# Attention weights loaded behind x's first row tile, and their column sums placed behind the turning of rows

## The chip, the cores and the metric

The kernel runs on 8 cores of one Trainium2 chip. Two cores share one of four batches: both compute keys and values of what they need of the sequence, and each returns half of the rows. Time is device microseconds of the slowest core. Each core has five engines that take their instructions in order and meet through semaphores: PE (TensorE, matmuls and transposes), DVE (VectorE), ACT (ScalarE), POOL (GpSimd) and SP (SyncE, here only transfers). SP, ACT and POOL can issue transfers between HBM and the core's memory.

## The reference

With x of shape [4, 2048, 256], `xn = layernorm(x)` and 16 heads of 16 channels:

```python
qk = xn @ W_attn;  q, k = split(qk);  v = xn
y  = softmax(q k^T / 4, causal) v                      # first attention
e  = v[1:] - y[:-1]
qa = -leaky_relu(-q[1:] / 4, 0.02);  ka = sigmoid(0.02 * (xn[:-1] @ W_k2) / 4)
y2 = tril(qa ka^T) e                                   # second, without softmax
xr, xk = mixes of xn and xn shifted by one row, by mu_r and mu_k
out = x + (y + y2) @ W_proj + sigmoid(xr @ W_r^T) * (relu(xk @ W_k^T)^2 @ W_v^T)
```

## The kernel before

A first stage (`project_stage`) works through x in four chunks of 512 rows, each of four row tiles of 128. For a chunk, DVE takes the mean and variance of each tile (`statistics`), the reciprocal deviation together with a root on ACT (`deviation`), and normalises the four tiles to `xn` (`normalise`). PE turns each [128, 256] tile into [channels, rows] with the identity (`turn_rows`, 8 transposes into banks 0 and 1), ACT copies the banks to `xnt` (`copy_rows`), and PE multiplies by `w_attn` (`q_and_k`, four groups into banks 2 to 5, each of two contractions; a float32 matmul shows as two instructions, so a chunk has 16). ACT writes the high float16 half of each group (`halves`), DVE the low half, and SP stores both to HBM. PE then turns the feed-forward weights (`turn_weights`), makes the second keys' projection (`k_two`, with `w_k2`, banks 6 and 7) and turns the rows of the next chunk. Chunks 2 and 3 also do the feed-forward gate. The attention stage follows, from about 65 us to the end, and is not touched.

The float16 halves need a scale that keeps them in range. It comes from the weights: ACT squares the two [128, 512] parts of `w_attn` into `wsq`, PE multiplies them by a matrix of ones into bank 7 (`weight_norms`, four matmul instructions), and DVE takes maxima of the sums and makes the scale (`half_scales`), with one root on ACT in between. ACT's `halves(0)` waits for the scale.

The order of work on each engine is written out in the code. What matters for the change, in the order of issue before it: on **PE**, `weight_norms`, `turn_rows(0)`, then the loop over chunks; on **ACT**, one root on a constant, the transfers of `w_attn` (512 KB), `w_k2` (256 KB) and `hidden` (0.5 KB: one number for each partition, which tells whether the rows before are padding), a wait for `w_attn`, the two squares, `deviation(0)`, `copy_rows(0)`, the root of the sums, `deviation(1)`, `halves(0)`; on **SP**, chunk 0 of x as four transfers of one tile (128 KB each, semaphores `x_first[0..3]`), sixteen-step offsets on the semaphores, chunks 1 to 3 of x (512 KB each), three feed-forward weights (256 KB each), two mixing vectors, then the stores. DVE's order (not changed) is: ones, `statistics(0)`, `deviation(0)`, `normalise(0)`, `half_scales`, `statistics(1)`, `deviation(1)`, then the loop. POOL reads `hidden` in `make_fill`, behind the value copy and the masks.

Of the kernel before, what the change touches and what calls it, by code (L numbers as in the profile page):

```python
# [21 lines left out]
P = 128  # L22
# [160 lines left out]
def project_stage(nc, ap, scr, val, first, mix, ctx_stores):  # L183
# [3 lines left out]
    with ExitStack() as ctx:  # L187
        def sb(name, shape, dt=FP32):
            return ctx.enter_context(nc.sbuf_tensor(name, shape, dt))

        def sem(name):
            return ctx_stores.enter_context(nc.semaphore(name))
# [12 lines left out]
        w_k2 = sb("w_k2", [P, CB, C])  # L205
# [22 lines left out]
        x_first = [sem(f"x_first{j}") for j in range(TPC)]  # L228
        wsq_done = sem("wsq_done")
        w_attn_loaded = sem("w_attn_loaded")  # L230
        w_k2_loaded = sem("w_k2_loaded")
# [61 lines left out]
        def own_before(c):  # L293
            return max(0, c - OWN_CHUNK)
# [176 lines left out]
        def turn_ka(pe, c, k):  # L471
            pe.wait_ge(ka_done, START + c * 2 + 2)
            for j in range(TPC):
                last = nc.tensor.transpose(bank[6 + k][:, P * j:P * (j + 1)], ka[c][:, j, P * k:P * (k + 1)],
                                           ident[:, :])
            last.then_inc(kat_done, 1)
# [10 lines left out]
        def project_tensor(pe):  # L487

            def weight_norms():
                pe.wait_ge(scale_done, START + 1)  # L490
                for k in range(CB):
                    pe.wait_ge(wsq_done, k + 1)
                    nc.tensor.matmul(bank[7][:, :], ones[:, :], wsq[k], start=(k == 0), stop=(k == CB - 1)
                                     ).then_inc(wsum_done, 1)

            def turn_weights(i, dst):
                for k in range(CB):
                    for m in range(CB):
                        at = C * k + P * m
                        last = nc.tensor.transpose(dst[:, at:at + P], w_ffn[i][:, m, P * k:P * (k + 1)],  # L500
                                                   ident[:, :])
                last.then_inc(wt_done, 1)

            def turn_rows(c):
                for j in range(TPC):
                    pe.wait_ge(xn_done, START + c * TPC + j + 1)
                    for k in range(CB):
                        turned = nc.tensor.transpose(bank[k][:, P * j:P * (j + 1)],
                                                     xn[c % 2][:, j, P * k:P * (k + 1)], ident[:, :])
                        if j == TPC - 1:  # L510
                            turned.then_inc(xt_done, 1)

            def q_and_k(c):
                xt = xnt[c % 2]
                for m in range(4):

                    pe.wait_ge(low_done, START + c * 4 - 3 + m)
                    if m < CB:
                        pe.wait_ge(gate_done, START + own_before(c) * 2)
                    for k in range(CB):  # L520
                        last = nc.tensor.matmul(bank[2 + m][:, :], w_attn[:, k, P * m:P * (m + 1)],  # L521
                                                xt[:, k, 1:CH + 1], start=(k == 0), stop=(k == CB - 1))
                    last.then_inc(qk_done, 1)

            pe.wait_ge(consts, 3)
            weight_norms()
            turn_rows(0)
            for c in range(CPB):
                f = c - OWN_CHUNK
                pe.wait_ge(xnt_copied, START + c * CB + CB)  # L530
                q_and_k(c)
                if c == 0:
                    pe.wait_ge(w_ffn_loaded, 48)
                    turn_weights(0, bank[0])
                    turn_weights(1, bank[1])
                elif c == 1:
                    turn_weights(2, bank[0])
                if f < 0:
                    for j in range(2):
                        k_two(pe, c, 0, j)  # L540
                    pe.wait_ge(wt_copied, 2 + c)
                    turn_rows(c + 1)
                    for j in range(2):
                        k_two(pe, c, 1, j)
                elif c + 1 < CPB:
                    for x in range(4):
                        k_two(pe, c, x // 2, x % 2)
                    for x in range(4):
                        gate_rows(pe, f, x // 2, x % 2)
                    for k in range(CB):  # L550
                        turn_ka(pe, c, k)
                    turn_rows(c + 1)

        def project_scalar(act):
# [9 lines left out]
            def deviation(g):  # L564
                some = groups[g]
                act.wait_ge(mv_done, START + some.stop)
                nc.scalar.activation(std[:, some], mv[:, some, 1], ACT.Sqrt, bias=eps[:, :]).then_inc(std_done, 1)
# [34 lines left out]
            def own(c):  # L602
# [7 lines left out]
                for m in range(CB):  # L610
# [4 lines left out]

            act.wait_ge(consts, 1)
            nc.scalar.activation(norm[:, 0:1], eps[:, :], ACT.Sqrt).then_inc(norm_done, 1)
            act.dma_start(w_attn[:, :, :], ap["w_attn"].rearrange("(k p) n -> p k n", p=P)
                          ).then_inc(w_attn_loaded, 16)
            act.dma_start(w_k2[:, :, :], ap["w_k2"].rearrange("(k p) n -> p k n", p=P)).then_inc(w_k2_loaded, 16)  # L620
            act.dma_start(first.hidden[:, :], ap["hidden"]).then_inc(first.hidden_loaded, 16)
            act.wait_ge(w_attn_loaded, 16)
            for k in range(CB):
                nc.scalar.activation(wsq[k], w_attn[:, k, :], ACT.Square).then_inc(wsq_done, 1)
            deviation(0)
            copy_rows(0)
            act.wait_ge(scale_done, START + 3)
            nc.scalar.activation(norm[:, :], norm2[:, :], ACT.Sqrt).then_inc(norm_done, 1)
# [138 lines left out]
        def project_sync(sp):  # L767
            def rows(dram, c):
                return dram[CH * c:CH * (c + 1), :].rearrange("(j p) c -> p j c", p=P)

            for j in range(TPC):
                sp.dma_start(x_all[:, j, :], x_rows[:, j, :]).then_inc(x_first[j], 16)
            for s in (*started, *first.steps.values()):
                sp.sem_inc(s, START)
            for c in range(1, CPB):
                tiles = slice(TPC * c, TPC * (c + 1))
                sp.dma_start(x_all[:, tiles, :], x_rows[:, tiles, :]).then_inc(x_loaded[c], 16)
            for i, name in enumerate(("w_r", "w_k", "w_v")):
                sp.dma_start(w_ffn[i], ap[name].rearrange("(k p) n -> p k n", p=P)).then_inc(w_ffn_loaded, 16)
            with nc.allow_non_contiguous_dma(reason="256 mixing weights, one per partition"):  # L780
                for i, name in enumerate(("mu_r", "mu_k")):
                    sp.dma_start(mu[:, i, :], ap[name].rearrange("(k p) -> p k", p=P)).then_inc(mu_loaded, 16)
            for c in range(CPB):
                f = c - OWN_CHUNK
                ts = slice(CH * c, CH * (c + 1))
                sp.wait_ge(xn_done, START + c * TPC + TPC)
                sp.dma_start(rows(scr.xn, c), xn[c % 2][:, :, :]).then_inc(xn_stored[c % 2], 16)
                if c == 0:
                    sp.wait_ge(zeroed, 1)
                    sp.dma_start(scr.xn[T:T + 1, :], zrow[:, :]).then_inc(tail_stored, 16)  # L790
                for m in range(4):
                    sp.wait_ge(low_done, START + c * 4 + m + 1)
                    dst = scr.q if m < CB else scr.k
                    channels = slice(P * (m % CB), P * (m % CB + 1))
                    sp.dma_start(dst[:, channels, ts].rearrange("s r t -> r s t"), part[c % 2][:, m, :, :]
                                 ).then_inc(part_stored[c % 2], 16)
                if f < 0:
                    sp.wait_ge(ka_done, START + c * 2 + 2)
                    sp.dma_start(rows(scr.ka, c), ka[c][:, :, :]).then_inc(ka_stored, 16)
                if c == 1:  # L800
                    sp.wait_ge(part_stored[0], START + 64)
                    sp.wait_ge(first.k_cleared, 1)
                    sp.wait_ge(first.q_cleared, 1)
                    load_halves(sp, first.k, K_HALVES, scr.k, 0, first.k_loaded)
                    load_halves(sp, first.q, Q_HALVES, scr.q, 0, first.q_loaded)

        return project_vector, project_tensor, project_scalar, project_gpsimd, project_sync, last_odd_heads, last_step


# [1403 lines left out]
```

## Time and profile before

| | |
|---|---|
| time, median of 3 runs | 521.69 us (520.4 to 522.25) |
| profiled execution: time | 522.96 us |
| its span, slowest core (core 7) | 521.2 us |
| spans of the eight cores | 516.6 to 521.2 us |
| busy on core 7: PE, DVE, ACT, POOL | 484.2, 424.0, 332.1, 81.6 us |
| chain that ended last: PE, DVE, issue, ACT, DMA | 53%, 31%, 8%, 5%, 1% |
| line 521 (`q_and_k`) on PE | 64 matmuls, 30.6 us |

The chain of waits is followed back from the last instruction to what released each one; its shares tell which engine a microsecond has to be taken from. A span starts with the first instruction; the time has a little more around it. `PEld` is PE's loading of stationary operands and overlaps its matmuls. An `ACTq` or `SPq` row is the issue of a transfer, not the transfer itself. In a timeline row the releaser in brackets is what ended the engine's idle time.

### The profile page before, as it was taken

The page shows a single profiled execution, that of the slowest core. Times are in us where ns is not written, and L with a number is a line of the kernel's source. Part 1 is how long each engine was busy: PE and PEld are TensorE (multiplying, and loading weights), DVE is VectorE, ACT ScalarE, POOL GpSimd, SP SyncE. Part 2 cuts the span into 40 slices and gives each one's busy share as a digit, 9 for nine tenths or more (in the row PEclk, how much of TensorE's full clock was granted, in tenths as well). Part 3 has the DMA queues.
Part 4 walks back from the last instruction along what each step waited for, and adds up shares of the span by engine and source line. Part 5 has one row for each costly group of instructions (what it writes and reads, how often), then busy time and mean ns, then how long its engine had stood idle before and what let it go on. Part 6 is the DMA issues. An engine that isn't in the chain of part 4 may idle for free.

```text
span 521.2 us, 11011 instructions; the slowest of 8 cores (516.6 to 521.2 us)
## 1 busy us (share of the span) xinstructions
PE 484.2 (93%) x4108; PEld 195.1 (37%) x4108; DVE 424.0 (81%) x1159; ACT 332.1 (64%) x423; POOL 81.6 (16%) x133
## 2 busy tenths in 40 slices
PE   3999887989999999999999999999999999998996
PEld 1466543334333332323232322213213224336885
DVE  3877599899999999999999999999999951105773
ACT  2364424455476777888878787877886888980000
POOL 1734006361202000210000000000101001110322
PEclk9899898999999999999999999999999999997999
DMA  7568724620044000009050000003001004100001
GB/s 195 190 166 154 186 82 61 103 92 23 21 62 82 22 2 22 22 2 122 2 163 0 2 2 2 1 1 97 28 2 42 0 11 141 34 1 2 12 33 42
DMA packets 28647, 29.02 MB, mean 56 GB/s; under 512 B 3729, under 2 KB 27538, under 8 KB 28594
## 3 DMA queue, kind: packets, MB, share of 16 engines
q1 hardware_dynamic: 24770, 22.42, 18.5%
q10 hardware_dynamic: 2704, 2.62, 2.1%
q0 software_dynamic: 1120, 3.28, 2.1%
q8 instruction: 32, 0.52, 0.4%
q14 instruction: 21, 0.17, 0.1%
HBM read 17.44 MB, written 10.75 MB: 54 GB/s over the span
## 4 chain that ended last, share of the span: by engine, by line
PE 53%; DVE 31%; issue 8%; ACT 5%; DMA 1%; SPq 0%; DVEq 0%; POOLq 0%; POOL 0%; ACTq 0%
DVE pmax L2105 19%; PE acc L1820 14%; PE slot L1751 10%; DVE sums L2100 7%; PE pbank L521 6%; PE score L1782 6%; ACT prob L2029 3%; PE pbank L454 2%; DVE sums L2094 2%; PE score L1022 2%; PE score L1831 2%; DMA x_all<-x_in 1%; PE acc L1046 1%; DVE pmax L2100 1%; PE slot L993 1%
## 5 line engine op out<-in xcount | busy, mean ns | idle before, releaser
L2029 ACT ACTIVATE prob<-score 128x1024 f32<-128x1024 f32 (+3 forms) x320 | 269.6, 896 | 66.9 <-PE score L1782 32.5
L2105 DVE TENSOR_REDUCE pmax<-slot 128x1 f32<-128x512 f32 x336 | 210.5, 682 | 3.0 <-PE slot L1751 2.3
L1751 PE MATMUL slot<-kst,qst 64*128 64x512 f16 (+3 forms) x616 | 168.8, 351 | 12.2 <-DVE pmax L2100 6.1
L1820 PE MATMUL acc<-prob,val 128*17 128x512 f32 (+3 forms) x1280 | 149.0, 537 | 0.2 <-ACT yt L2014 0.2
L1782 PE MATMUL score<-qst,kst 64*128 64x512 f16 (+3 forms) x640 | 137.3, 353 | 2.1 <-ACT prob L2029 1.4
L2100 DVE CUSTOM_DVE_ANT_0 sums<-slot,mask_qk 128x256 bf16<-128x256 f32 (+3 forms) x256 | 111.8, 485 | 6.4 <-PE slot L1751 4.4
L1751 PEld LDWEIGHTS slot<-kst,qst 64*128 64x128 f16 x616 | 45.4, 94 | 163.9 <-DVE pmax L2105 102.1
L1782 PEld LDWEIGHTS score<-qst,kst 64*128 64x128 f16 x640 | 36.3, 94 | 46.6 <-ACT prob L2029 36.5
L1789 PE MATMUL score<-mask_kq,pick 64*128 64x64 f16 x512 | 38.7, 192 | 0.0
L1820 PEld LDWEIGHTS acc<-prob,val 128*17 128x17 f32 x1280 | 21.6, 95 | 37.9 <-issue 32.4
L1789 PEld LDWEIGHTS score<-mask_kq,pick 64*128 64x128 f16 x512 | 30.8, 96 | 9.3 <-issue 0.9
L521 PE MATMUL pbank<-xnt,w_attn 128*128 128x512 f32 x64 | 30.6, 634 | 2.6 <-ACT xnt L561 2.6
L1978 POOL TENSOR_TENSOR res<-res,kact 128x1024 f32<-128x1024 f32 x2 | 4.7, 2350 | 171.6 <-DMA kact<-x_in 171.6
L1099 ACT ACTIVATE kst<-score 128x256 f32<-128x256 f32 x8 | 3.1, 384 | 44.4 <-PE score L1022 44.4
L1133 DVE TENSOR_TENSOR kst<-slot,strict 128x512 f32<-128x512 f32 x21 | 13.9, 684 | 19.5 <-PE score L969 16.4
L2137 DVE RECIPROCAL early_den<-slot 128x16 f32<-128x16 f32 x8 | 2.1, 258 | 29.7 <-PE slot L1858 29.7
L2100 DVE DVE_READ_ACCUMULATOR2_ANT pmax<- 128x1 f32 x256 | 21.2, 83 | 0.0
L521 PEld LDWEIGHTS pbank<-xnt,w_attn 128*128 128x128 f32 x64 | 12.7, 201 | 18.0 <-issue 14.6
L575 ACT ACTIVATE part<-pbank,halfscale 128x512 f16<-128x512 f32 x16 | 10.8, 688 | 12.6 <-PE pbank L521 12.6
L1994 POOL DMA_DIRECT2D y_scratch<-yt x8 | 4.5, 565 | 77.6 <-ACT yt L2014 77.6
L454 PE MATMUL pbank<-w_k,xnt 128*128 128x256 f32 x64 | 16.5, 400 | 0.0
L2094 DVE CUSTOM_DVE_ANT_0 sums<-slot,vnext 128x512 bf16<-128x512 f32 x24 | 15.6, 685 | 0.2 <-ACT vnext L2057 0.2
(176 smaller groups left out, 434.1 us busy)
## 6 DMA issues: line engine op xcount, KB each, us to landing
qst<-q_scratch SPq DMA_DIRECT2D x24, 128.0 KB, 5.8
kst<-k_scratch SPq DMA_DIRECT2D x18, 128.0 KB, 5.0
xn_scratch<-xn SPq DMA_DIRECT2D x4, 512.0 KB, 8.7
q_scratch<-part SPq DMA_DIRECT2D x8, 256.0 KB, 3.5
k_scratch<-part SPq DMA_DIRECT2D x8, 256.0 KB, 4.0
y_scratch<-yt POOLq DMA_DIRECT2D x8, 256.0 KB, 2.4
x_all<-x_in SPq DMA_DIRECT2D x3, 512.0 KB, 7.8
earlier<-y_scratch SPq DMA_DIRECT2D x3, 512.0 KB, 4.6
```

Of the source, the lines that this page charges most:

```text
L454: last = nc.tensor.matmul(bank[6 + u][:, C * j:C * (j + 1)], xt[:, k, t0:t0 + P], w_k2[:, k, :], start=(k == 0), stop=(k == CB - 1))
L521: last = nc.tensor.matmul(bank[2 + m][:, :], w_attn[:, k, P * m:P * (m + 1)], xt[:, k, 1:CH + 1], start=(k == 0), stop=(k == CB - 1))
L575: nc.scalar.activation(part[c % 2][:, m, 0, :], bank[2 + m][:, :], ACT.Copy, scale=first.halfscale[:, m // CB:m // CB + 1]).then_inc(hi_do ...
L1133: nc.vector.tensor_tensor(am[k % 2][:, a, :, :], inner_bank(k, a), strict[:, :].unsqueeze(1).to_broadcast([P, QH, P]), ALU.mult).then_inc( ...
L1751: last = nc.tensor.matmul(slot[w % SLOTS][:, at:at + wd], qst[c % BUFS][rows_of(h), column(n, h), P * i:P * (i + 1)], kst[seg][rows_of(h), ...
L1782: last = nc.tensor.matmul(score[r % 2][:, e, 0:wd], keys, qst[c % BUFS][rows_of(h), column(n, h), t0:CH], start=True, stop=not diag)
L1789: last = nc.tensor.matmul(score[r % 2][:, e, queries], first.pick[part][rows, :], first.mask_kq[rows, :], start=False, stop=(part == 1))
L1820: last = nc.tensor.matmul(acc[PAD * h:PAD * h + VW, cut(c, j):CH], val[:, j, VW * (QH * n + h):VW * (QH * n + h + 1)], p[:, h % 2, 0:wd], ...
L2029: nc.scalar.activation(prob[(2 * b + half) % (2 * PROBS)][:, :, 0:wd], score[r % 2][:, :, 0:wd], ACT.Exp, scale=by).then_inc(exp_done, 1)
L2094: last = nc.vector.tensor_tensor_reduce(out=sums[w % SLOTS][:, at:at + wd], in0=src, in1=stage[joins.index(join_of[w]) % STAGES][:, h % SH ...
L2100: last = nc.vector.tensor_tensor_reduce(out=sums[w % SLOTS][:, at:at + wd], in0=src, in1=mask_qk[:, CH - wd:CH], scale=1.0, scalar=LOWEST, ...
L2105: last = nc.vector.tensor_reduce(dst, src, AX.X, ALU.max)
```

## The change

PE turns the rows of chunk 0 before it sums the squared weights. ACT issues `hidden` first, waits until x's first row tile is there, issues `w_attn`, takes the root of chunk 0's variances and only then waits for `w_attn` and squares it. `w_k2` is issued by SP, behind the second chunk of x. No computation is added or removed.

```diff
--- before.py
+++ after.py
@@ -523,8 +523,8 @@
                     last.then_inc(qk_done, 1)
 
             pe.wait_ge(consts, 3)
+            turn_rows(0)
             weight_norms()
-            turn_rows(0)
             for c in range(CPB):
                 f = c - OWN_CHUNK
                 pe.wait_ge(xnt_copied, START + c * CB + CB)
@@ -615,14 +615,14 @@
 
             act.wait_ge(consts, 1)
             nc.scalar.activation(norm[:, 0:1], eps[:, :], ACT.Sqrt).then_inc(norm_done, 1)
+            act.dma_start(first.hidden[:, :], ap["hidden"]).then_inc(first.hidden_loaded, 16)
+            act.wait_ge(x_first[0], 16)
             act.dma_start(w_attn[:, :, :], ap["w_attn"].rearrange("(k p) n -> p k n", p=P)
                           ).then_inc(w_attn_loaded, 16)
-            act.dma_start(w_k2[:, :, :], ap["w_k2"].rearrange("(k p) n -> p k n", p=P)).then_inc(w_k2_loaded, 16)
-            act.dma_start(first.hidden[:, :], ap["hidden"]).then_inc(first.hidden_loaded, 16)
+            deviation(0)
             act.wait_ge(w_attn_loaded, 16)
             for k in range(CB):
                 nc.scalar.activation(wsq[k], w_attn[:, k, :], ACT.Square).then_inc(wsq_done, 1)
-            deviation(0)
             copy_rows(0)
             act.wait_ge(scale_done, START + 3)
             nc.scalar.activation(norm[:, :], norm2[:, :], ACT.Sqrt).then_inc(norm_done, 1)
@@ -775,6 +775,9 @@
             for c in range(1, CPB):
                 tiles = slice(TPC * c, TPC * (c + 1))
                 sp.dma_start(x_all[:, tiles, :], x_rows[:, tiles, :]).then_inc(x_loaded[c], 16)
+                if c == 1:
+                    sp.dma_start(w_k2[:, :, :], ap["w_k2"].rearrange("(k p) n -> p k n", p=P)
+                                 ).then_inc(w_k2_loaded, 16)
             for i, name in enumerate(("w_r", "w_k", "w_v")):
                 sp.dma_start(w_ffn[i], ap[name].rearrange("(k p) n -> p k n", p=P)).then_inc(w_ffn_loaded, 16)
             with nc.allow_non_contiguous_dma(reason="256 mixing weights, one per partition"):
```

## Rows read from the trace of the kernel before

**Rows 1.** Chain of waits, core 7, 0 to 60 us: start us, us, what

```profile
2.18 7.34 DMA x_all<-x_in
...
13.64 1.09 ACT xnt L561 x2
...
14.77 8.84 PE pbank L521 x16
...
59.65 0.81 PE pbank L521
```

**Rows 2.** Timeline, core 7: start, us, engine, line, tiles, [idle before <-releaser]

```profile
3.31 0.17 DVE L423 MEMSET p_ones<- 128x128 f32 x1 [3.31 <-DMA x_all<-x_in]
...
5.20 1.49 SPq L777 DMA_DIRECT2D x_all<-x_in  x3
...
7.38 1.15 ACT L624 ACTIVATE kact<-w_attn 128x512 f32<-128x512 f32 x2 [5.07 <-DMA w_attn<-w_attn_in]
...
8.15 3.69 PE L493 MATMUL pbank<-kact,p_ones 128*128 128x512 f32 x4 [8.15 <-ACT kact L624]
...
8.67 1.55 SPq L779 DMA_DIRECT2D res<-w_v_in  x1
...
12.21 1.41 PE L508 MATMUL pbank<-p_ident,xn 128*128 128x128 f32 x8 [0.37 <-DVE xn L347]
...
13.05 0.68 DVE L364 TENSOR_REDUCE norm<-pbank 128x2 f32<-128x512 f32 x1
```

**Rows 3.** Stretches of core 7: busy per engine, PEclk, DMA share, GB/s; one queue row

```profile
0.00:4.50 4.50, 0.00 (x0) 0.00 (x0) 0.45 (x2) 1.49 (x2) 1.53 (x9) 1.00 0.53 77
...
4.50:5.20 0.70, 0.00 (x0) 0.00 (x0) 0.00 (x0) 0.00 (x0) 0.00 (x0) 1.00 0.03 6
...
5.20:8.00 2.80, 0.00 (x0) 0.00 (x0) 0.29 (x1) 0.62 (x2) 0.00 (x0) 1.00 0.98 311
...
16.00:18.00 2.00, 2.00 (x3) 0.67 (x2) 1.95 (x9) 0.28 (x1) 1.41 (x6) 0.50 0.98 309
...
q10 hardware_dynamic: 88, 0.18, 90.3%
```

**Rows 4.** Issues of core 7 up to 25 us, us to landing; loads of x

```profile
DMA to landing us min/median/max: 2.4/7.3/10.3
...
w_attn<-w_attn_in ACTq DMA_DIRECT2D x1, 512.0 KB, 6.4
...
res<-w_v_in SPq DMA_DIRECT2D x1, 256.0 KB, 10.0
```

**Rows 5.** Timeline, core 0

```profile
11.62 1.97 PE L508 MATMUL pbank<-p_ident,xn 128*128 128x128 f32 x8 [0.85 <-DVE xn L347]
...
14.64 9.18 PE L521 MATMUL pbank<-xnt,w_attn 128*128 128x512 f32 x16 [1.05 <-ACT xnt L561]
```

**Rows 6.** Timeline of PE, core 4

```profile
13.70 7.14 PE L521 MATMUL pbank<-xnt,w_attn 128*128 128x512 f32 x16 [1.15 <-ACT xnt L561]
...
56.63 7.57 PE L521 MATMUL pbank<-xnt,w_attn 128*128 128x512 f32 x16 [1.43 <-ACT xnt L561]
```

**Rows 7.** Timeline, core 7, 15 to 31 us

```profile
17.72 0.30 ACT L567 ACTIVATE std<-mv,eps 128x4 f32<-128x4 f32 x1 [2.91 <-DVE mv L320]
...
18.42 0.69 ACT L575 ACTIVATE part<-pbank,halfscale 128x512 f16<-128x512 f32 x1 [0.40 <-PE pbank L521]
...
19.38 1.58 DVE L347 TENSOR_SCALAR xn<-x_all,mean,rstd 128x256 f32<-128x256 f32 x4
...
23.45 1.03 PE L500 MATMUL pbank<-p_ident,res 128*128 128x128 f32 x8
...
26.05 1.04 PE L508 MATMUL pbank<-p_ident,xn 128*128 128x128 f32 x8
```

**Rows 8.** Spans and mean granted clock of two cores

```profile
core 4: 518.0 us, clock 0.981
...
core 7: 521.2 us, clock 0.977
```

## The prediction

> **What bounds the kernel now.** I read the page first. PE is busy 484.2 of 521.2 us and heads the chain of waits, so in the long attention part a microsecond is bought or lost only on PE or on what it waits for. The change touches none of that. It edits the first 25 us, and the question is when PE gets through chunk 0 there.
>
> So I read the chain of waits of the slowest core for its first 60 us [rows 1]. It runs: the last row tile of x landing (up to 9.52), vector statistics, turning of rows on PE at 12.21, the ACT copy at 13.64, the query and key matmuls of chunk 0 at 14.77, and from there PE almost without a gap until chunk 3 at 59.65. The weights are not on that chain. The timeline [rows 2] shows where they are: w_attn has landed when ACT squares it at 7.38, and PE sums the squares from 8.15 to 11.84, while it would otherwise stand idle for x.
>
> Then I asked what the transfers do meanwhile [rows 3]. Until 4.5 us the core moves 77 GB/s x 4.5 = 347 KB, in 4.5 to 5.2 next to nothing, then 311 GB/s x 2.8 = 871 KB by 8.0. Between 2.9 and 4.6 only ACT's queue moved packets (88, all of w_attn), although all four tiles of x had been issued by 2.18 [rows 1]. x's tiles 1 to 3 therefore stand behind w_attn's 512 KB. Of the seven loads of x the quickest landed 2.4 us after issue, their median is 7.3 [rows 4].
>
> Last, how far a gain made here reaches the end. Core 4 reaches the matmuls of the fourth chunk at 56.63, core 7 at 59.65 [rows 1, 6]; their spans are 518.0 and 521.2 [rows 8]. The 3.0 us survive as 3.2. I take a factor of 1, and as scatter of the end the 1.9 us between the lowest and highest time before (520.4 to 522.25).
>
> **The change part by part.** Times are those of core 7, which sets the span. The profiled execution took 522.96 us, 1.8 above its span and 1.3 above the median 521.69; I form the difference on the profiled execution and take it off the median.
>
> *x ahead of w_attn.* L is the moment when x's fourth tile can be read, now 9.52 [rows 1]. Issued at 2.18 and landing at best 2.4 us later [rows 4] it is 4.6 at the earliest. Four tiles are 524 KB: 347 KB by 4.5, nothing until 5.2, the rest at 311 GB/s takes 0.57 us, so 5.8, and 0.4 to the landing gives 6.1; that is core 7's own slow start with nothing beside it. I take 5.4, between the ends. The wait is at ACT: w_attn's DMA is issued at about 3.35 (tile 0 is read at 3.31, [rows 2]) rather than 0.95. Behind the waiting issue on ACT stand only deviation(0) and the squares, and for them DVE's reciprocal and PE's sums. `hidden` (0.5 KB) goes first; it is first read by POOL in `make_fill`, behind the value copy and all the masks, so the order costs nothing there, but its 128 tiny pieces now stand beside x's tile 0: 0 to 0.3 us, I take 0.1, inside L.
>
> *w_attn later.* x and w_attn together are 1,048 KB: 347 by 4.5, 701 at 311 GB/s from 5.2 is 2.25 us, so 7.45, and with a share for x's second chunk (issued at 5.20, [rows 2]) and the landing 8.0. Ends: 7.2 with no share, and 3.35 + 6.4 (its own issue-to-landing now, [rows 4]) = 9.8. PE can sum 0.77 later (7.38 to 8.15, [rows 2]): 8.8, at the latest 10.6. deviation(0) ahead of the squares costs nothing: one 0.30 us instruction that is ready at L + 0.8 = 6.2, before w_attn lands.
>
> *The order on PE.* Turning starts 2.69 us after L (12.21 - 9.52): 8.1. It takes 1.41 us on core 7, behind the sums, and 1.97 on core 0 [rows 2, 5]; nothing will have run on PE ahead of it, so I take the longer: done at 10.1. The sums follow at 10.1 (max of 10.1 and 8.8), 3.69 us for the four matmuls [rows 2], say 3.6 until the next can start: done at 13.7. The ACT copy of the turned rows (1.09) hides beneath them. So the query and key matmuls start at 13.7, against 14.77: 4.1 us of earlier x buy only 1.1, because the 3.7 us of sums lost the cover they had.
>
> *The clock.* These 16 matmuls take 7.14 us on core 4 and 9.18 on core 0, 8.84 on core 7 [rows 1, 5, 6]. On core 7 PE stood 1.15 us for the copy between turning and matmuls, and in 16 to 18 us the granted clock read 0.50, the lower of its two levels (1.2 of 2.4 GHz), with 3 matmuls begun in 2 us [rows 3]; core 4's 7.14 is 0.43 a matmul once its end is off, the rate of the higher level. After the change PE goes from the sums into these matmuls with no pause, so a fall between them should go, while the first rise may come later, as PE starts cold at 8.1 with short, paced turns. I take the middle of 7.14 and 9.18, 8.1. End: 13.7 + 8.1 = 21.8, against 23.6 [rows 1]. That is 1.8 us. With both ends of the clock 20.8 and 22.9.
> The Trainium skill, "TensorE: Matmul & The Clock Gate", section "What's actually happening", says that throttled is the default and activity releases it. By that rule alone a PE that never pauses pays once for the rise and never for a second fall; core 7's fall behind a pause agrees, and the sum by it would be 7.1 to 8.1 for the 16 matmuls, 1.8 to 2.8 us of gain; with core 0's row it is 0.7.
>
> *What could be late next.* DVE reads the sums at 13.05 now [rows 2] and would at 13.7, 0.65 later; all that hangs on it moves by 0.65: the scales, then chunk 1's deviation on ACT (17.72 + 0.30, to 18.7), so that ACT starts splitting at 18.7 rather than 18.42 [rows 7]. Four splits of 0.69 end at 21.5, before PE's end of 21.8. Chunk 1's rows are normalised by 20.96 + 0.65 = 21.6, and turning them starts 2.6 us after the end of the matmuls (26.05 - 23.45): 24.4. Cost 0, with 0.6 us in hand if PE is fast (20.8 + 2.6 = 23.4 still leaves 1.8).
> *w_k2 on SP.* One more issue (0.5 us) behind x's second chunk, ahead of the later chunks, the three other weights and mu. Its reader, the second projection, starts 0.9 us after PE's end, at 22.7, over 9 us after it can have landed (5.7 + 7.3, the median of x's loads, [rows 4]). What it pushes back by its 256 KB: x's chunks 2 and 3 (read only after chunk 0's splits) and w_v, issued at 8.67 and landing 10.0 later, at 18.7 to 20.2 with the issue's own length [rows 4]; the same bytes were ahead of it before in ACT's queue. PE wants it at 21.8. Cost 0, at worst 0.5 us. The store of chunk 0's normalised rows comes from SP behind these issues; the first to wait for it is chunk 2's normalising.
>
> Sum: -1.8 us, 521.7 - 1.8 = 519.9.
>
> **The rivals.** *B, x still shares.* w_attn issued at 3.35 may reach the engines at 4.5 while tiles 2 and 3 wait, and take its packets first as it does now (a row of w_attn is 2 KB, one of x 1 KB). L is then 6.7 (half of 5.2 to 8.0 given away). For it: 2.9 to 4.6 us of rows 3, ACT's queue alone. Against: x's packets are then already queued on SP. End of the matmuls 6.7 + 2.69 + 1.97 + 3.65 + 8.1 = 23.1: gain 0.5, 521.2.
> The Trainium skill, "DMA: Bandwidth & Descriptors", section "Queues, rings and completion order", has each engine go round the queues and drain a whole packet from one before it turns to the next. By that rule the queue that arrives late gets a full turn; the sum would be this rival's. Rows 3 agree that a turn can be long.
>
> *C, slower: the uncovered sums.* One mechanism on PE: sums behind the turning put 3.65 us between two links of the chain where 1.15 (the copy) was. The new start is L + 2.69 + 1.97 + 3.65 = L + 8.3 and the old one 14.77, so from L = 6.5 on the matmuls start later than before. If the first microseconds are slow for another reason than w_attn (the gap at 4.5 to 5.2 is one with nothing moving) and tile 1 still starts after 5.2, three tiles at half of 311 GB/s take 2.5 us: L = 5.2 + 2.5 + 0.4 = 8.1, start 16.4, 1.6 later; some of it comes back through the clock (8.84 to 8.1, 0.7): +0.9, 522.6. Against it: one tile did land in 2.4 us [rows 4], and in the 1.6 us before the gap what moved was w_attn.
>
> *D, the start is faster and the end does not show it.* The slowest core is picked out of eight by what happens later (the 1.9 us of scatter). The gain there is 1.8 on average, but if only the slow starters gain, cores like 4 (already at 56.63) become the slowest: 518.0 + 1.8 - 1.3 = 518.5 is their time now, so they cap the gain only if they lose. With half of the late scatter of 1.9 us falling on the core that wins most now, 0.9 of the 1.8 is hidden: 520.8.
>
> **How the numbers follow.** My forecast has 0.58, B 0.20, C 0.12, D 0.10. Forecast's own spread: L between 4.6 and 6.1 is +-0.8, the clock +-1.0, together 518.3 to 521.4. Range 518.0 to 522.2, which leaves half of C out above. A measurement of this kernel tells 0.3% (1.6 us) from nothing, so faster means under 520.1: the forecast lies only just beyond it, 0.75 of its chance, some of D, little of B: 0.49. Slower means over 523.3, which is C with none of the clock given back (521.7 + 1.6): about half of C, 0.07. Same 0.44.
>
> **What would show it.** Right: statistics of x's fourth tile end at 5 to 6.5; turning starts near 8.1 and precedes the sums; the query and key matmuls start near 13.7 directly behind the sums and end at 21 to 22.5; chunk 1's first split on ACT near 18.7; cores' starts on chunk 3 near 57.9. Wrong: L over 6.5 (C), squares later than the end of turning (w_attn landing after 9.3), PE idle between the sums and the matmuls or ahead of the turning of w_r, or an earlier start at 58 us with an unchanged span (D).

## The result and the profile after

The changed kernel takes 518.14 us, the median of 18 runs, and the kernel before takes 519.85 us, the median of 18 runs beside them. The ratio is 0.9964, with a 95% interval of 0.9952 to 0.9976, which is 1.9 us less (1.2 to 2.5). I had forecast 1.8 us less and 519.9 us. The size of the change came out; the time did not, because it was taken off a base, 521.69, that lay 1.84 above the kernel's own median over more runs. 518.14 lies only 0.14 above the low end of my range.

First the page of the changed kernel's profile (the busy rows of section 1, the granted clock and the transfers by fortieths of the span, line 521 of section 5). The profiled execution took 516.87 us.

```profile
span 515.1 us, 11012 instructions; the slowest of 8 cores (513.2 to 515.1 us)
...
PE 478.6 (93%) x4108; PEld 194.0 (38%) x4108; DVE 421.4 (82%) x1159; ACT 331.6 (64%) x423; POOL 81.4 (16%) x133
...
PEclk9999998999999999999999999999999999997999
...
L521 PE MATMUL pbank<-xnt,w_attn 128*128 128x512 f32 x64 | 28.3, 593 | 1.1 <-ACT xnt L561 1.1
```

PE is still the bound. Line 521 (64 matmuls over all chunks) lost 2.3 us of 30.6, and the idle time before it fell from 2.6 to 1.1 us: the wait for the ACT copy in chunk 0 is gone. The page is that of core 2, the slowest core of this execution; what follows is core 7, as before.

The two profiled executions differ by 6.1 us (522.96 and 516.87), three times what the runs say. So the pair must hold something that is not the change's. The stretches of core 7 show it (us, then busy time of PE, its weight loads, DVE, ACT and POOL, the granted clock, DMA share, GB/s). First before:

```profile
40.00:50.00 10.00, 10.00 (x29) 5.50 (x28) 9.12 (x12) 4.71 (x9) 5.08 (x10) 0.92 0.80 144
50.00:60.00 10.00, 8.56 (x41) 7.29 (x40) 1.75 (x4) 4.66 (x8) 0.00 (x0) 0.81 1.07 240
60.00:70.00 10.00, 8.81 (x27) 3.71 (x26) 9.14 (x17) 3.73 (x6) 0.00 (x0) 0.99 0.41 138
```

and after:

```profile
4.50:5.20 0.70, 0.00 (x0) 0.00 (x0) 0.37 (x1) 0.00 (x0) 0.00 (x0) 1.00 0.69 18
...
16.00:18.00 2.00, 2.00 (x6) 0.89 (x5) 1.79 (x9) 0.00 (x0) 1.44 (x6) 1.00 1.07 347
...
40.00:50.00 10.00, 10.00 (x37) 6.64 (x35) 7.04 (x10) 4.84 (x8) 3.59 (x10) 1.00 0.98 177
50.00:60.00 10.00, 8.85 (x37) 5.52 (x36) 6.54 (x10) 5.75 (x10) 0.00 (x0) 1.00 0.81 233
```

Before, the granted clock of this core read 0.81 from about 46 us to 60 us; all eight cores of that execution show such a stretch, between 7.6 and 15.2 us long. After, it reads 1.00. It is no trait of the kernel: the second profile of before, below, does not have it. The stretch 16:18, by contrast, is the change's: before, three matmuls began in 2 us at a granted 0.50 [rows 3]; after, six began at 1.00.

The chain of waits of core 7 after, its first 60 us (start, length, what):

```profile
2.18 3.88 DMA x_all<-x_in
...
8.85 1.94 PE pbank L508 x8
10.78 3.41 PE pbank L493 x4
14.20 7.06 PE pbank L521 x16
21.26 0.87 PE pbank L500 x8
...
53.65 1.09 ACT xnt L561 x2
54.78 5.42 PE pbank L521 x12
```

Against [rows 1]: x is on the chain for 3.88 us instead of 7.34, the sums (line 493) are a link of the chain now, the copy (line 561) is none in chunk 0, and the 16 matmuls take 7.06 instead of 8.84. They end at 21.3 instead of 23.6. The timeline of the same core has the rest:

```profile
2.99 0.39 ACTq L620 DMA_DIRECT2D w_attn<-w_attn_in  x1
...
6.08 0.43 DVE L316 BATCH_NORM_STATS2 stats<-x_all 128x6 f32<-128x256 f32 x1 [0.82 <-DMA x_all<-x_in]
...
9.39 1.15 ACT L625 ACTIVATE kact<-w_attn 128x512 f32<-128x512 f32 x2 [2.23 <-DMA w_attn<-w_attn_in]
...
10.58 3.62 PE L493 MATMUL pbank<-kact,p_ones 128*128 128x512 f32 x4
10.69 1.09 ACT L561 ACTIVATE xnt<-pbank 128x512 f32<-128x512 f32 x2
...
13.99 7.27 PE L521 MATMUL pbank<-xnt,w_attn 128*128 128x512 f32 x16
...
18.52 1.82 ACT L575 ACTIVATE part<-pbank,halfscale 128x512 f16<-128x512 f32 x3
```

ACT squares w_attn at 9.39 and the first sum starts at 10.58, behind line 508; between the squares and the sums lay 0.77 us before [rows 2], so the weights are ready 0.4 us ahead of need. The copy at 10.69 lies wholly beneath the sums.

In many runs of the experiments below, and in one run of the changed kernel above (552.78 us, no part of the ratio), the cores of one die or of both ran longer at a lower granted clock, and the means over cores given there take only cores whose mean granted clock is above 0.975.

### The profile page after: what moved, and what is told of

It is laid out like the page before. It is cut to its first block, busy times and chain, and to the rows that moved or that the text cites. A ratio compares the mean times of both kernels' runs of the same rounds, so it can differ in the third digit from the quotient of the medians.

```text
span 515.1 us, 11012 instructions; the slowest of 8 cores (513.2 to 515.1 us)
## 1 busy us (share of the span) xinstructions
PE 478.1 (93%) x4108; PEld 193.2 (38%) x4108; DVE 421.3 (82%) x1159; ACT 331.8 (64%) x423; POOL 81.7 (16%) x133
## 4 chain that ended last, share of the span: by engine, by line
PE 53%; DVE 31%; issue 8%; ACT 5%; DMA 1%; ACTq 0%; SPq 0%; POOLq 0%; DVEq 0%; POOL 0%
DVE pmax L2108 19%; PE acc L1823 14%; PE slot L1754 9%; DVE sums L2103 7%; PE score L1785 6%; PE pbank L521 5%; ACT prob L2032 4%; PE pbank L454 2%; DVE sums L2097 2%; PE score L1834 2%; PE score L1025 1%; PE acc L1049 1%; DVE pmax L2103 1%; PE score L1847 1%; PE slot L996 1%
## 5 line engine op out<-in xcount | busy, mean ns | idle before, releaser
L521 PE MATMUL pbank<-xnt,w_attn 128*128 128x512 f32 x64 | 28.4, 596 | 1.1 <-ACT xnt L561 1.1
```

## The experiments

Kernels are compared by the mean span of their cores over all runs of a kernel, against the kernel before in the same batch; intervals are 95%, by resampling whole runs. That is a mean over cores and not the slowest core's time. Where I name "start" and "end", these are the start and the end of the 16 query and key matmuls of chunk 0, and the mean over the eight cores of one profile.

**Batch 1: the parts.** The change again:

> The changed kernel again, beside the three that take it apart. Median 1.8 us under the kernel before (ratio 0.9964). If the 6 us between the two profiled executions were the change's and not the lower clock of 0.81 that only the execution before showed in 45 to 60 us, the ratio would be 0.988.

Measured: 515.07 against 516.65, -1.58 (-2.08 to -1.07). By the time of the slowest core the ratio was 0.9952 (0.9924 to 0.998), not the 0.988 that the two profiled executions would give. The gain repeats.

Only the order on PE:

```diff
-            weight_norms()
             turn_rows(0)
+            weight_norms()
```

> Only PE's order is changed: the transfers are those of before. Theory (the sums lose their cover, the pause before the matmuls goes): x's fourth tile still at 9.5, turning at 12.2 to 14.1, sums to 17.7, the matmuls of chunk 0 from 17.7 to about 25 against 23.6 before: 1.2 to 2 us slower, ratio 1.002 to 1.004. Rival (the gain is the clock's, from a PE that does not pause): faster, ratio 0.997.

Measured: +1.32 (0.77 to 1.83). PE on core 7, timeline:

```profile
12.37 1.94 PE L508 MATMUL pbank<-p_ident,xn 128*128 128x128 f32 x8 [12.37 <-DVE xn L347]
14.10 3.62 PE L493 MATMUL pbank<-kact,p_ones 128*128 128x512 f32 x4
17.52 7.50 PE L521 MATMUL pbank<-xnt,w_attn 128*128 128x512 f32 x16
```

The sums have lost their cover: 3.4 us between turning and matmuls where the copy took 1.15. This is the mechanism of my rival C, with L left where it was, and it costs. Part of it comes back because the matmuls no longer run at the low clock (7.04 to 7.50 on the eight cores).

Only the transfers:

```diff
+            act.dma_start(first.hidden[:, :], ap["hidden"]).then_inc(first.hidden_loaded, 16)
+            act.wait_ge(x_first[0], 16)
             act.dma_start(w_attn[:, :, :], ...)
-            act.dma_start(w_k2[:, :, :], ...)
-            act.dma_start(first.hidden[:, :], ap["hidden"]).then_inc(first.hidden_loaded, 16)
+            deviation(0)
...
+                if c == 1:
+                    sp.dma_start(w_k2[:, :, :], ...)
```

> Only the transfers and ACT's order are changed; PE sums first, as before. Theory: w_attn lands at 8.4 to 9.6, sums from 9.2 to 10.4, so the turning, ready at 8.7, stands behind them until 12.8 to 14, the matmuls start at 15.4 to 16.5 against 14.8: 0 to 1 us slower, ratio 1.000 to 1.002. Rival (the earlier landing of x is worth its 3.4 us by itself, PE's order does not matter): as fast as the changed kernel, ratio 0.996.

Measured: -0.25 (-0.73 to 0.30), nothing that can be told from zero. Core 7:

```profile
9.97 3.75 PE L493 MATMUL pbank<-kact,p_ones 128*128 128x512 f32 x4 [9.97 <-ACT kact L625]
13.52 1.92 PE L508 MATMUL pbank<-p_ident,xn 128*128 128x128 f32 x8
16.48 7.14 PE L521 MATMUL pbank<-xnt,w_attn 128*128 128x512 f32 x16 [1.05 <-ACT xnt L561]
```

x is there early (its fourth tile at 6.2 to 6.6 us), but PE stands first in line for w_attn. The sums now begin at 9.97 instead of 8.15 [rows 2], and the rows that are ready wait behind them. Neither half gains; together they do. The 16 matmuls took 7.14 us on all eight cores here, although PE paused 1.05 to 1.15 us for the copy on each: here the turning follows the sums without a gap. A pause of this length does not by itself make them slow. The mean did not move, but the cores came closer together: 515.1 to 516.9 in its profile.

The change without ACT's wait:

```diff
             act.dma_start(first.hidden[:, :], ap["hidden"]).then_inc(first.hidden_loaded, 16)
-            act.wait_ge(x_first[0], 16)
             act.dma_start(w_attn[:, :, :], ...)
```

> The changed kernel without ACT's wait for x's first tile: w_attn is issued at 1.4 us. Theory (w_attn's 512 KB stand before x's tiles 1 to 3 wherever they are issued early): the fourth tile at 8 to 9, the matmuls of chunk 0 from 16.5, end at 23.6 to 24: ratio 0.999 to 1.002. Rival (moving w_k2 and PE's order do it, the wait does not matter): ratio 0.996.

Measured: +0.52 (0.08 to 1.03). DVE on core 7:

```profile
5.02 0.43 DVE L316 BATCH_NORM_STATS2 stats<-x_all 128x6 f32<-128x256 f32 x1 [0.62 <-DMA x_all<-x_in]
8.75 0.75 DVE L316 BATCH_NORM_STATS2 stats<-x_all 128x6 f32<-128x256 f32 x2 [3.30 <-DMA x_all<-x_in]
```

The third tile of x is awaited for 3.3 us. With the order of ACT's list as changed and only the wait gone, x shares with w_attn as before: the wait is what makes the change work.

**Batch 2: the clock, and what the sums cost.** The kernel before, profiled again:

> The kernel before, profiled once more. If the granted clock of 0.81 in 45 to 60 us is an event of the one execution and not a trait of the kernel, it is gone or on few cores, and chunk 3's matmuls start near 57.5 instead of 59.65 on the slow starters. If it is a trait, it is there on all eight cores.

Its page of cores and, under it, the stretches of core 1:

```profile
core 0: 514.1 us, clock 0.987
core 1: 518.1 us, clock 0.986
...
core 6: 518.2 us, clock 0.989
```

```profile
14.00:18.00 4.00, 2.85 (x6) 1.24 (x5) 3.34 (x14) 1.18 (x3) 3.23 (x11) 0.70 0.98 301
...
50.00:60.00 10.00, 8.54 (x44) 6.70 (x43) 3.40 (x5) 4.34 (x8) 0.00 (x0) 1.00 1.11 222
```

The 0.81 of the other execution is absent: on all eight cores the granted clock reads 1.00 from 20 to 62 us. The chunk-0 matmuls of cores 1 and 6 took 8.84 and 9.34 us, those of the six others 7.14:

```profile
10.30 1.41 PE L508 MATMUL pbank<-p_ident,xn 128*128 128x128 f32 x8 [0.82 <-DVE xn L347]
12.87 7.14 PE L521 MATMUL pbank<-xnt,w_attn 128*128 128x512 f32 x16 [1.15 <-ACT xnt L561]
...
12.73 1.41 PE L508 MATMUL pbank<-p_ident,xn 128*128 128x128 f32 x8 [1.03 <-DVE xn L347]
15.29 8.84 PE L521 MATMUL pbank<-xnt,w_attn 128*128 128x512 f32 x16 [1.16 <-ACT xnt L561]
```

(Cores 0 and 1.) Core 0 starts 2.4 us before core 1 and gains another 1.7 by the clock. Chunk 3 starts at 53.84 on core 0 and 57.96 on core 1, 4.1 apart, and their spans are 4.0 apart. Cores 1 and 6 are the slowest: in this execution the first 25 us chose the slowest core. The first profile agrees only in the main: there core 5 reached chunk 3 at 57.98, 1.35 behind core 4, and its span was 1.4 shorter (516.6 against 518.0). After the change the eight cores start chunk 3 within 1.1 us (53.73 to 54.80).

The slow matmuls of the kernel before are of two kinds. Of the 16 core records in its two profiles seven show more than 7.14 us (8.56 to 9.34). These are 15 to 18 us of two cores of the first profile, core 0 and then core 7:

```profile
15.00:18.00 3.00, 3.00 (x4) 1.15 (x4) 2.60 (x14) 0.30 (x1) 2.12 (x9) 1.00 1.02 320
...
15.00:18.00 3.00, 3.00 (x4) 1.08 (x4) 2.67 (x14) 0.28 (x1) 2.17 (x10) 0.51 1.00 319
```

Both began four matmuls in 3 us, where core 4 began eight. On core 7 (and on cores 2 and 6, and core 1 of the second profile) the turning had run in 1.41 us and the granted clock then read 0.50: a fall, in the pause or just behind it. On core 0 (and on core 3, and core 6 of the second profile) the turning itself had taken 1.97 us and no fall is recorded: PE was still at the slow rate, and the rise came late.

The kernel before with the pause filled: the same four sums are made a second time, into a free bank, between turning and matmuls.

```diff
             turn_rows(0)
+            for k in range(CB):
+                nc.tensor.matmul(bank[6][:, :], ones[:, :], wsq[k], start=(k == 0), stop=(k == CB - 1))
```

> Kernel before, with the four matmuls of the sums run a second time (result unused) between the turning and the matmuls of chunk 0, so PE does not pause there. Theory (the pause let the clock fall): the 16 matmuls take 7.0 to 7.5 us on all cores instead of 7.14 to 9.18; they start 2.3 us late or, with the clock already high, 0.6 late; end between 1 us earlier and 1 us later than before. Rival (the clock of that stretch has nothing to do with the pause): the 7.14 to 9.18 stays and the end moves by the extra 0.6 to 2.3 us.

Measured: +0.45 (-0.09 to 1.04). Core 7:

```profile
12.50 1.88 PE L529 MATMUL pbank<-kact,p_ones 128*128 128x512 f32 x4
14.22 7.04 PE L521 MATMUL pbank<-xnt,w_attn 128*128 128x512 f32 x16
```

The matmuls took 7.04 on all eight cores. So matmuls laid into the pause keep the 16 behind it from running slowly. The edit closes the pause and adds work ahead of the 16 at once, so it does not tell which of the two does it. The added matmuls take 1.9 to 3.4 us themselves, which uses the gain up.

The sums in bfloat16 instead of float32 (two matmul instructions, not four), on the changed kernel:

```diff
-        ones = sb("p_ones", [P, P])
+        ones = sb("p_ones", [P, P], BF16)
...
-        wsq = [mix.kact[:, k, :] for k in range(CB)]
+        wsq = [mix.kact[:, k, :].bitcast(BF16)[:, 0:CH] for k in range(CB)]
```

> The changed kernel with ones and squares in bfloat16, so the sums are two matmuls of one pass instead of four longer ones: 0.9 us at the low clock instead of 3.4. Theory (the sums are the price the change pays, 2.3 us of start): the matmuls of chunk 0 start at 11.8 to 12.2, held by ACT's copy, instead of 13.2 to 14.1, but run colder: 8 instead of 7.1 us. End 0.5 to 1.2 us earlier than with the change, ratio to before 0.994. Rival (the low clock takes back what the shorter sums give): same as the changed kernel, 0.996.

Measured: -2.33 (-2.75 to -1.89) against before. Core 7:

```profile
10.31 1.06 PE L493 MATMUL pbank<-kact,p_ones 128*128 128x512 bf16 x2
11.56 7.21 PE L521 MATMUL pbank<-xnt,w_attn 128*128 128x512 f32 x16 [0.20 <-ACT xnt L561]
```

The sums take 1.06 instead of 3.4, and the matmuls start at 11.2 to 11.8, 2.3 earlier than with the change in batch 1 (means). The uncovered sums are on the path, as the sum of the prediction had them. Not all of it arrives at the end of the matmuls, 1.5 earlier: core 7 is one of only two cores with 7.14 or 7.21, and on the six others the 16 matmuls took 8.05 to 8.44, near the 8 that I had expected. And the same edit on the kernel before, where they are covered:

> The kernel before with the same bfloat16 sums. Theory (there the sums lie under the wait for x): the start stays at 14.8; the clock is colder at the turning, so the 16 matmuls take 8.8 to 9.2 on more cores: 0 to 0.7 us slower, ratio 1.000 to 1.001. Rival (sums cost wherever they stand): 1 us or more faster.

Measured: +1.76 (1.21 to 2.30), well outside what I expected. Core 4, chain of waits, then stretches:

```profile
11.91 1.77 PE pbank L508 x7
...
14.93 9.71 PE pbank L521 x16
```

```profile
15.00:19.00 4.00, 4.00 (x5) 1.78 (x6) 3.45 (x18) 0.46 (x2) 2.90 (x12) 1.00 0.82 262
19.00:23.00 4.00, 4.00 (x9) 1.66 (x8) 3.30 (x9) 1.25 (x3) 2.85 (x11) 1.00 0.11 39
```

Less work on PE, off the path, made the kernel slower: the turning takes 1.97 and the 16 matmuls 8.60 to 10.14 on all cores, against 7.14 on six cores of before. Nothing else on PE differs, so the long covered sums had been raising the clock for what follows. In 15:19 five matmuls begin in 4 us and in 19:23 nine: the late rise again, now on every core.

**Batch 3: the warm start.** The change again:

> The changed kernel once more, as the measure for the three beside it: ratio 0.995 to 0.997 to the kernel before; mean span of undisturbed cores near 515.0, turning at 8.6 to 9.4, matmuls of chunk 0 at 13.1 to 14.5, 7.0 to 7.4 us long.

Measured: -1.99 (-2.48 to -1.51), matmuls 7.04 to 7.23.

The changed kernel with 32 transposes of the identity ahead of the turning, into a bank that is not in use:

```diff
             pe.wait_ge(consts, 3)
+            for i in range(32):
+                nc.tensor.transpose(bank[7][:, 0:P], ident[:, :], ident[:, :])
             turn_rows(0)
```

> The changed kernel with 32 transposes of the identity (result unused) on PE while it waits for x, from about 1.7 to 5 or 8.5 us. Theory (what is left to gain in the change's order is the low clock of the turning and of the sums): turning 1.41 us instead of 1.94, sums 1.8 to 2.4 instead of 3.4, matmuls start at 11.5 to 12.5 instead of 13.2 to 14.5: 1.5 to 2 us of mean span less. If the pause between the last filler and the turning lets the clock fall again, 0 to 0.5 us. Rival (the start is held by w_attn's landing, squares at 8.4 to 9.6): sums cannot start before 10.3, gain under 0.7.

Measured: -2.93 (-3.36 to -2.49), and against the changed kernel of this batch -0.94 (-1.35 to -0.53). Core 7:

```profile
1.63 5.53 PE L527 MATMUL pbank<-p_ident 128*128 128x128 f32 x32 [1.63 <-POOL p_ident L658]
8.89 1.41 PE L508 MATMUL pbank<-p_ident,xn 128*128 128x128 f32 x8 [1.72 <-DVE xn L347]
10.14 1.88 PE L493 MATMUL pbank<-kact,p_ones 128*128 128x512 f32 x4
11.86 7.04 PE L521 MATMUL pbank<-xnt,w_attn 128*128 128x512 f32 x16
19.59 1.09 PE L500 MATMUL pbank<-p_ident,res 128*128 128x128 f32 x8 [0.70 <-DMA res<-w_v_in]
```

Turning falls from 1.94 to 1.41 and the sums from 3.62 to 1.88, by work that costs nothing because PE had none until 8.9. The matmuls end 2.0 us earlier than the changed kernel's (18.96 against 20.99, means). Not all of it arrives: on six cores line 500 now waits 0.2 to 0.7 us for w_v, which had been early enough for an end at 21.8.

Both together:

> Both: bfloat16 sums and the 32 filling transposes. Theory: matmuls of chunk 0 start at 11.0 to 11.6 (turning 1.41 us, then ACT's copy) and take 7.1 us instead of 8.1: mean span 1 to 1.5 us under bfloat16 sums alone (513.6), ratio to before 0.992. Rival (w_attn's landing holds the start): same as bfloat16 sums alone.

Measured: -2.98 (-3.42 to -2.51), the same as the warm start alone. On core 7 the sums take 0.82, but the matmuls wait for the copy and start at 11.99, and line 500 again waits for w_v.

The change with w_k2 left in ACT's list, behind w_attn:

> The changed kernel with w_k2 issued by ACT right behind w_attn instead of by SP behind x's second chunk. Theory (w_k2's place costs nothing either way): same as the changed kernel within 0.3 us of mean span, though x's second chunk lands up to 1 us later, which nobody waits for. Rival (w_k2 beside w_attn delays it, and the squares end behind the turning): squares at 9 to 10.5, sums 0.3 to 0.8 late, 0.5 us slower.

Measured: -1.55 (-1.96 to -1.05), start 13.3 to 14.4 against 13.0 to 14.7 for the change in this batch. Against the changed kernel of this batch, directly, that is 0.44 more (0.06 to 0.95), where I had expected no more than 0.3 either way. It rests on six runs of each, and the matmuls of chunk 0 end no later in its profile (20.78 against 20.99), so the rival's mechanism, a late w_attn, is not what it shows. A small advantage of w_k2 on SP is not excluded; its cause stays open.

The start of the stage and the spans tell one story. The two profiles of before average an end of 22.4 (22.97 and 21.80):

| kernel | end of the matmuls, mean | against 22.4 | mean core span against before |
|---|---|---|---|
| after, batch 1 | 21.07 | -1.3 | -1.58 |
| PE order only | 23.89 | +1.5 | +1.32 |
| transfers only | 22.92 | +0.5 | -0.25 |
| no wait | 23.60 | +1.2 | +0.52 |
| pause filled | 22.68 | +0.3 | +0.45 |
| bf16 sums, after | 19.53 | -2.9 | -2.33 |
| bf16 sums, before | 24.04 | +1.6 | +1.76 |
| after, batch 3 | 20.99 | -1.4 | -1.99 |
| w_k2 on ACT | 20.78 | -1.6 | -1.55 |
| warm start | 18.96 | -3.4 | -2.93 |
| warm, bf16 sums | 18.66 | -3.7 | -2.98 |

A microsecond at the end of chunk 0's matmuls is worth close to one at the end of the kernel. The column of ends comes from one execution each, so half a microsecond in it is not to be read. The warm start and the bfloat16 sums each beat both kernels: their means lie 0.9 and 0.75 us below those of the changed kernel. The second figure compares batches 1 and 2, whose intervals overlap, and is the weaker. Their lowest times are 516.26 and 516.40 us.

## Why the prediction was right and where it was wrong

**The base, wrong.** I took the gain off 521.69, the median of three runs. This is the term that put the forecast time off. The 18 runs give 519.85; the three shown first (520.4, 522.25, 521.69) are among the six highest of them. 519.85 - 1.8 would have been 518.05; 518.14 was measured. With three runs spread over 1.9 us the base was uncertain by as much as the effect, and I used the spread only as scatter of the end.

**The profiled execution, read as typical.** I noted that it took 1.3 us more than the median and did not ask where. On the chain, chunk 3 moved from 59.65 to 54.78, 4.9 us, where I had expected 57.9. At the end of chunk 0's matmuls the difference was 2.3; the other 2.5 fell between there and chunk 3, in the stretch at 0.81. My sign "cores' starts on chunk 3 near 57.9" was therefore useless.

**x ahead of w_attn, right in kind, late by 0.7.** Readable at 6.08 on core 7 (5.6 to 6.2 over the cores), expected 5.4 within 4.6 to 6.1. In 4.5 to 5.2 us little moved again (18 GB/s on core 7, 15 to 60 on the eight), though x stood first. I had read this gap off core 7 alone: in the same execution of before the eight cores moved 6 to 165 GB/s in that stretch, and in the second profile core 7 moved 209. It is neither fixed to the start nor shown to be w_attn's. From there to the turning it took 2.77, expected 2.69.

**w_attn, expected 8.0, squared from 9.39** (7.38 to 9.63 over the cores). The late end of 9.8 was the better estimate: ACT issued the load at 2.99 and read it 6.4 us later, the time that it took before [rows 4]. It cost nothing, but little was in hand: on core 1, where it is latest, squares at 9.63 and 0.77 more make 10.40, and the sums start at 10.48.

**Turning and sums, right.** 1.94 and 3.41 on the chain; expected 1.97 and 3.6. The matmuls start at 13.99 on core 7 and at 13.69 on average; expected 13.7. On core 7 x 0.7 later, and turning and sums 5.1 by the timeline instead of 5.6, leave 0.3. The price of the sums without cover is shown by the PE order alone (+1.3) and by the bfloat16 sums on the change (-2.33 with them, -1.58 without, in different batches).

**The clock, wrong in size.** This is the term of the gain that failed. I took 8.1 us for the 16 matmuls, the middle between 7.14 and 9.18. They took 7.04 to 7.27 on all cores of the change's profile, 7.04 to 7.41 in its repeat. I had kept the possibility that PE, cold at 8.1 us, would rise late; but the sums are 3.4 us of work with no pause right ahead, and the rise falls into them or into the first matmul behind them (3.02 to 3.67 us for the sums over the cores, 3.60 to 3.75 before). The two ends of my range were also not one thing, as I had it with "a fall between them should go": 8.84 on core 7 was a fall and 9.18 on core 0 a late rise. So the end on core 7 is 21.26 and not 21.8, and the gain there 2.3. Over all cores it is less, because nine of the 16 core records of before show 7.14 and had nothing to win back: against its two profiles the mean end moved by 1.3 to 1.6. The forecast 1.8 came from one core's start gain (1.1, measured 0.8 there) and half of its clock (0.7, measured 1.6 there); the measured -1.9 agrees with it partly by luck, as the mean over cores shows.

**w_k2, no cost seen.** On SP it was no slower than on ACT in the experiment, and w_v was not late either (line 500 follows with no wait). First split on ACT 18.52, expected 18.7.

**The rivals.** B, x still shares: refuted with the wait in place, and confirmed as the mechanism without it (third tile at 8.75, +0.52). C, uncovered sums: the mechanism is real, its condition (L over 6.5) was not met; with L at 9.5 it costs 1.3. D, a gain that the end does not show: refuted, the mean span moved by as much as the start and the slowest core's time by -1.9. Its premise was the wrong way round: in the second profile of before slow starters set the time, and they have most to gain. My factor of 1 was read off two cores of one execution; the table bears it out, core 5 of that execution would not have.

## What to carry to other kernels

Where an engine has several pieces of preparation, order the transfers and the work together: the same data-first order was worth nothing measurable in the transfers alone and cost 1.3 us on PE alone. Before hiding or shortening work on PE in a cold start, look at what its matmuls do behind it: covered work may be what raises the clock, and idle time ahead of the first real matmul is best given to throwaway ones. Before a forecast of an absolute time, ask how far the base is known, and whether the profile shows a stretch of lower clock that belongs to one execution.

## What the runs showed of the hardware

The granted clock reads 1.00 from the start and shows a fall, but not that PE begins at the lower of its two levels: the first turnings and sums run at half rate (0.85 us a sum against 0.43 warm) in stretches that read 1.00, and the bfloat16 sums on the kernel before ran the matmuls at half rate for some microseconds at 1.00. The duration of a matmul is the better witness.

A granted clock of 0.81 came for 7.6 to 15.2 us on all cores of one execution of the kernel before and went away while PE stayed busy. The Trainium skill, "TensorE: Matmul & The Clock Gate", section "Seeing it yourself", describes a step to 13/16 (81%) for a die with several cores on dense matmuls, held while the load lasts. The size agrees; the holding does not in that execution, since in the stretch 60:70 the clock read 0.99 with PE busy 8.81 of 10 us. In seven of the experiments' profiles some or all cores also read 0.81, from 58 to 62 us on, and later for longer (core 7 of the run with w_k2 on ACT: 0.81 throughout 95 to 215 us, PE busy 117 of 120), which agrees better. What starts it was not tested.

Between 4.5 and 5.2 us core 7 moved 6 GB/s before the change [rows 3] and 18 after it, with w_attn behind x's first tile, but 209 in the second profile of before. Its DMA engines were busy 0.03, 0.69 and 0.78 of that time, so the two low figures need not have one cause. It stays open.
